# Inverse norms spread by 32-row tiles into the four score banks, with new loop orders on four engines

## The chip, the cores and the metric

The kernel runs on 8 cores of one Trainium2 chip. Each core works on its own 2 of the 16 sequences, with no traffic between cores. The metric is the device time of the slowest core in microseconds (us), lower is better. The kernel before has a median of 468.45 us over 3 runs (466.53 to 469.22).

Five engines work side by side on a core, each through its own instruction list in strict order: PE (TensorE, matrix products), DVE (VectorE), ACT (ScalarE), POOL (GpSimd) and SP, which here only issues DMAs. They wait for one another with counting semaphores; `done["kn"]`, for instance, counts units whose keys are normalised. An instruction that waits holds up everything behind it on its engine.

## The reference, cut to what matters

A gated block of four parts runs over x of shape 16 x 128 x 128: a cross attention with a state-space filter, a mixture of 8 experts, a second cross attention, and at the end six layers of local attention with a gated feed-forward network. Only the last part is touched:

```python
for i in range(DEPTH):                       # DEPTH = 6
    x = attn_layer(shift_tokens(x), Wqkv[i], q_scale[i], k_scale[i], Wo[i]) + x
    x = ffn_layer(shift_tokens(x), ln_g[i], ln_b[i], W1[i], b1[i], W2[i], b2[i]) + x

def attn_layer(x, Wqkv, qs, ksc, Wo):        # 16 heads of 64, 128 tokens
    q, k, v = jnp.split(x @ Wqkv, 3, -1)
    q = l2norm(q) * qs                       # divided by its own norm, per head and token
    k = l2norm(k) * ksc
    q, k = rotated(q), rotated(k)            # rotary tables, with a scale per position
    out = local_attention(q, k, v)           # softmax over a band of 32 tokens
    return out @ Wo                          # heads put side by side again

def ffn_layer(x, ...):
    xn = (x - mean) / sqrt(var + 1e-05) * g + b
    a, gate = jnp.split(xn @ W1 + b1, 2, -1)
    return a * gelu(gate) @ W2 + b2
```

The norm of a query or key is the root of a sum of 64 squares. The kernel works out all 16 heads x 2 inverse norms at once as a 128 x 128 tile, and multiplies the rotated q and k by them.

## The kernel before, in words

**Units.** The last part is 12 units: unit n is layer n // 2 of sequence n % 2. Unit n + 2 needs the output of unit n, and the two sequences take turns, so that a loop over h holds parts of up to four units at once: `new` = h, `mid` = h - 1, `old` = h - 2 and `late` = h - 3. Each of PE, DVE, ACT and POOL has such a loop, for h from 3 to 14, with the first units written out ahead of it. The order in each is written by hand; no planner is behind it.

**One unit.** In this order: `x_out_turned` (ACT) copies the turned input to SBUF; `rows_of(n, x, half)` (PE) makes queries (x = 0) and keys (x = 1) in two halves each, in the two banks of pC; `squared` (ACT) writes their squares; `multiplied` (DVE) multiplies each by two rotary tables; `turned` (POOL) adds the two products; `squares_summed` (PE) adds the squares per head; `norms_inverted` (DVE) takes an inverse root in 11 small instructions, of which the second, L1646, and the rest read and write SBUF; `values` (PE) makes v in two halves in the banks of pC. Then come the steps that the change is about. `query_norms_spread` and `key_norms_spread` (PE, L1079 and L1071) multiply the tile of inverse norms with 0/1 matrices `query_heads` and `key_heads`, four products of 128 x 128 x 128 each, so that each norm stands beside the rows of its head; the results lie in pC bank 1 and pC bank 0. `queries_normed` and `keys_normed` (DVE, L1664 and L1672) multiply q and k by them. `scores` (PE, L1001 and L1007) puts the band mask and q times k in four banks, pA and pB, four heads each, in products of 32 rows of which four run at once. `maxima` (DVE), `exps` (ACT), `sums_inverted` (DVE), `probs` (POOL) and `probs_turned` (PE) make the softmax in four groups g of four heads; `probs_turned_out` (ACT) copies each turned group to SBUF; `outputs` (PE) multiplies with v, `attended_out` (ACT) copies, `projected` (PE) multiplies with Wo, `attended` (DVE) adds x. Then the feed-forward network: `shifted` (PE), `moments_out` (DVE), `root_of_variance` (POOL), `normed` (DVE), `normed_turned` (PE), `normed_out` (DVE), `gate_up` and `linear_up` (PE), `gelus` (ACT), `gated` (DVE), `down_turned` (PE), whose result is the input of unit n + 2 already turned, and `down` (PE) with `x_out` (DVE), which gives it upright.

**What sets the order.** In the loop of before PE goes: last transposes of unit `late`, outputs, both projections, values 1, shifted, values 0, both spreads, normed_turned, residual, gate_up, linear_up, scores of `old`, down_turned, down, then the rows of `mid` with three groups of transposes between them, and the sum of squares. The pC banks are shared by rows, squares' sums, values, spreads and the turned input, which is why `next_residual` and `rows_of` wait for `qn` and `kn`. `later_tables` and `layer_tables` (POOL, L618) make the rotary tables of a layer.

## Time and profile before

The three timed runs gave 466.53, 469.22 and 468.45 us. The profiled execution is one more; the profile shows its span on each core, from the first to the last instruction, and gives no time around it.

| what | value |
|---|---|
| span of the profiled execution, slowest core (core 2) | 464.2 us |
| spans of the 8 cores | 462.0 to 464.2 us |
| median of the three runs less that span | 4.25 us |
| PE busy | 360.8 us, 78% |
| DVE busy | 291.1 us, 63% |
| ACT busy | 259.8 us, 56% |
| POOL busy | 180.7 us, 39% |
| share of PE in the chain that ended last | 50% |

A row of the timeline reads: start, duration, engine, line of the kernel, operation, output <- input, shape, count, and in square brackets the idle time of the engine before it with its releaser. Rows of equal instructions that follow one another are merged. An fp32 product on PE leaves two records, so that 4 products count as x8.

### The profile page before, as it was taken

The page shows a single profiled execution, that of the slowest core. Times are in us where ns is not written, and L with a number is a line of the kernel's source. Part 1 is how long each engine was busy: PE and PEld are TensorE (multiplying, and loading weights), DVE is VectorE, ACT ScalarE, POOL GpSimd, SP SyncE. Part 2 cuts the span into 40 slices and gives each one's busy share as a digit, 9 for nine tenths or more (in the row PEclk, how much of TensorE's full clock was granted, in tenths as well). Part 3 has the DMA queues.
Part 4 walks back from the last instruction along what each step waited for, and adds up shares of the span by engine and source line. Part 5 has one row for each costly group of instructions (what it writes and reads, how often), then busy time and mean ns, then how long its engine had stood idle before and what let it go on. Part 6 is the DMA issues. An engine that isn't in the chain of part 4 may idle for free.

```text
span 464.2 us, 10423 instructions; the slowest of 8 cores (462.0 to 464.2 us)
## 1 busy us (share of the span) xinstructions
PE 360.8 (78%) x3788; PEld 293.2 (63%) x3788; DVE 291.1 (63%) x744; ACT 259.8 (56%) x808; POOL 180.7 (39%) x191
## 2 busy tenths in 40 slices
PE   0041964598978688988898989898989899898784
PEld 0020832598776467876776777786777777677563
DVE  0888677534646878685757676666666666666612
ACT  5923111165753437584848584848576666666660
POOL 0028001335062405277545454453635162525330
PEclk9999999999999799999999999999999999999976
DMA  6996000000004100000700060005200330000000
GB/s 131 307 331 230 3 1 0 0 1 3 0 2 159 74 4 0 2 1 3 232 2 1 1 222 14 1 1 166 70 1 1 112 123 2 1 2 1 1 1 13
DMA packets 4310, 25.81 MB, mean 56 GB/s; under 512 B 955, under 2 KB 2212, under 8 KB 3236
## 3 DMA queue, kind: packets, MB, share of 16 engines
q1 hardware_dynamic: 4260, 25.14, 16.9%
q8 instruction: 31, 0.51, 0.4%
q14 instruction: 19, 0.16, 0.1%
HBM read 25.01 MB, written 0.13 MB: 54 GB/s over the span
## 4 chain that ended last, share of the span: by engine, by line
PE 50%; issue 20%; ACT 10%; POOL 10%; DVE 8%; DMA 1%; POOLq 0%; SPq 0%; DVEq 0%; ACTq 0%
PE pD L1107 5%; PE pA L1007 5%; PE pD L1100 4%; ACT arena L1321 4%; PE pC L1053 4%; POOL arena L644 3%; POOL arena L639 3%; PE pC L1046 3%; DVE arena L1637 3%; PE pC L1071 3%; PE pC L1062 2%; PE pD L983 2%; PE pC L1079 2%; PE pD L1032 2%; PE pD L990 2%
## 5 line engine op out<-in xcount | busy, mean ns | idle before, releaser
L644 POOL TENSOR_TENSOR arena<-arena,rsum 128x512 f32<-128x512 f32 x48 | 49.6, 1042 | 93.7 <-DVE rsum L1714 93.6
L1637 DVE TENSOR_TENSOR arena<-pC,tables 128x1024 f32<-128x1024 f32 x48 | 58.6, 1224 | 19.0 <-ACT arena L1314 18.8
L639 POOL TENSOR_TENSOR arena<-arena 128x512 f32<-128x512 f32 x48 | 60.9, 1273 | 12.7 <-DVE arena L1637 12.7
L1046 PE MATMUL pC<-xsT,WL 128*128 128x128 f32 x384 | 50.4, 280 | 10.7 <-DVE arena L1637 9.0
L1046 PEld LDWEIGHTS pC<-xsT,WL 128*128 128x128 f32 x384 | 45.6, 191 | 15.5 <-issue 14.8
L1321 ACT ACTIVATE arena<-pB,nm 128x128 f32<-128x128 f32 x96 | 34.9, 413 | 2.1 <-DVE nm L1702 2.0
L1321 ACT ACTIVATE arena<-pA,nm 128x128 f32<-128x128 f32 x96 | 34.3, 394 | 0.0
L1283 ACT COPY arena<-pC 128x512 f32<-128x512 f32 x24 | 14.1, 586 | 34.9 <-PE pC L1053 34.9
L1314 ACT ACTIVATE arena<-pC 128x512 f32<-128x512 f32 x48 | 30.6, 640 | 4.4 <-PE pC L1046 3.7
L1702 DVE TENSOR_REDUCE nm<-pB 128x4 f32<-128x512 f32 x24 | 16.4, 686 | 24.1 <-PE pB L1007 24.1
L1053 PE MATMUL pC<-WL,xsT 128*128 128x512 f32 x48 | 26.2, 628 | 3.8 <-DVE arena L1637 3.8
L755 PE MATMUL pA<-ident_sb,XD 128*128 128x128 f32 x2 | 0.9, 447 | 36.4 <-DVE XD L175 26.9
L651 POOL TENSOR_TENSOR x_attended_b<-x_attended,B 128x128 f32<-128x128 f32 x12 | 5.4, 454 | 52.3 <-DVE x_attended L1721 52.3
L1007 PEld LDWEIGHTS pA<-arena 32*128 32x128 f32 x384 | 22.4, 186 | 5.1 <-issue 5.1
L1007 PE MATMUL pB<-arena 32*128 32x128 f32 x384 | 24.6, 276 | 0.0
L1007 PE MATMUL pA<-arena 32*128 32x128 f32 x384 | 24.6, 276 | 0.0
L1100 PE MATMUL pD<-arena 128*64 128x128 f32 x384 | 24.6, 283 | 0.0
L1107 PE MATMUL pD<-WL,arena 128*128 128x128 f32 x192 | 24.6, 281 | 0.0
L1295 ACT ACTIVATE gate<-pD,LC 128x128 f32<-128x128 f32 x36 | 10.6, 365 | 24.3 <-PE pD L983 24.3
L1321 ACT ACTIVATION_READ_ACCUMULATOR arena<-pB,nm 128x1 f32 x96 | 24.2, 252 | 0.0
L755 PEld LDWEIGHTS pA<-ident_sb,XD 128*128 128x128 f32 x2 | 0.4, 182 | 37.2 <-issue 37.2
L1107 PEld LDWEIGHTS pD<-WL,arena 128*128 128x128 f32 x192 | 22.3, 191 | 2.1 <-ACT arena L1335 1.9
(322 smaller groups left out, 973.8 us busy)
## 6 DMA issues: line engine op xcount, KB each, us to landing
WL<-w_l SPq DMA_DIRECT2D x6, 2624.0 KB, 10.6
arena<-mw SPq DMA_DIRECT2D x1, 2048.0 KB, 14.7
WL<-mw SPq DMA_DIRECT2D x1, 2048.0 KB, 21.5
W<-w SPq DMA_DIRECT2D x1, 972.0 KB
R<-r SPq DMA_DIRECT2D x1, 840.0 KB, 11.4
W<-w SPq DMA_DIRECT2D x1, 568.0 KB, 12.6
rope_sb<-rope SPq DMA_DIRECT2D x1, 384.0 KB
B<-l_b SPq DMA_DIRECT2D x1, 384.0 KB
```

Source lines behind the costliest of these rows:

```text
L639: pool.tensor_tensor(r[:, 4 * x + 1 + half, :], r[:, 4 * x + 1 + half, :], r[:, 4 * x + 3 * (1 - half), :], ALU.add).then_inc(done[f"{name ...
L644: pool.tensor_tensor(prob[:, 4 * g:4 * g + 4, :], prob[:, 4 * g:4 * g + 4, :], rsum[:, in_group(g)].unsqueeze(2).to_broadcast([T, 4, T]), ...
L1007: ins = pe.matmul(group(g)[:, 128 * c:128 * c + 128], r[at, 1 + half, c, :], r[at, 5 + half, c, :], start=False, stop=(c == 3 and half == ...
L1046: ins = pe.matmul(bank[name][:, 128 * c:128 * c + 128], weight(n, W_QKV + x * INNER + 512 * half + 128 * c, 128), xsT[:], start=True, stop ...
L1053: pe.matmul(bank[f"v{j}"], xsT[:], weight(n, W_QKV + 2 * INNER + 512 * j, 512), start=True, stop=True).then_inc(done[f"v{j}"], 1)
L1100: ins = pe.matmul(bank[f"O{j}"][o:o + E, at:at + T], v[:, n % 2, E * h:E * h + E], probT[:, h, :], start=True, stop=True)
L1107: ins = pe.matmul(bank["y"], oT[:, c, :], weight(n, W_O + D * c, D), start=(c == 0), stop=(c == 7))
L1283: act.copy(v[:, n % 2, eight(j)], bank[f"v{j}"]).then_inc(done[f"vo{j}"], 1)
L1314: act.activation(sq[:, 2 * x + half, :], bank[name[0] + name[1]], ACT.Square).then_inc(done[name[0] + "sq" + name[1]], 1)
L1321: ins = act.activation(prob[:, h, :], group(g)[:, 128 * (h % 4):128 * (h % 4) + 128], ACT.Exp, bias=nm[:, h:h + 1], accum_out=psums[:, h:h ...
L1637: dve.tensor_tensor(out_, src, tab, ALU.mult).then_inc(done[f"{name}m{b}"], 1)
L1702: dve.tensor_reduce(nm[:, in_group(g)], chunks(group(g)), AX.X, ALU.max, negate=True).then_inc(done[f"neg{g}"], 1)
```

## The change

The two spreads become one function, `norms_spread`. From unit 1 on each product reads only the 32 rows that hold its own norms, as a tile of 32 rows, and writes to another bank: chunk c goes to score bank c, the queries' to columns 0 to 127 and the keys' to columns 128 to 255. Unit 0 keeps the full-height products and the pC banks. The new function waits until the four groups of the unit before are copied out of the score banks. `queries_normed` waits for the keys' spread too. The loop orders of PE, ACT, DVE and POOL are rewritten; the first units are written out up to h = 3, and the loops start at h = 4. The arithmetic is the same.

```diff
-        pA = ctx.enter_context(nc.psum_tensor("pA", [128, 2, 512], F32))
-        pB = ctx.enter_context(nc.psum_tensor("pB", [128, 2, 512], F32))
+        pAB = ctx.enter_context(nc.psum_tensor("pAB", [128, 4, 512], F32))
+        pA, pB = pAB[:, 0:2, :], pAB[:, 2:4, :]
...
-"kr": pC[:, 0, :], "qr": pC[:, 1, :]
+"qr": pAB[:, :, 0:T], "kr": pAB[:, :, T:2 * T]
...
             def next_turned(n):
                 pe.wait_ge(V5e.sem, V5e.at("xn", n))
+                pe.wait_ge(done["vo1"], n)
                 pe.wait_ge(done["qn"], n)
-                pe.wait_ge(done["vo1"], n)
...
             def rows_of(n, x, half):
                 elif half == 0:
-                    pe.wait_ge(done["kn"], n)
+                    pe.wait_ge(done["vo0"], n)
+                    pe.wait_ge(done["kn"], min(n, 1))
...
+            def norms_spread(n):
                 pe.wait_ge(done["newt"], n + 1)
+                if n == 0:
+                    pe.wait_ge(done["vo0"], 1)
+                    pe.wait_ge(done["vo1"], 1)
+                for g in range(4):
+                    pe.wait_ge(done[f"p{g}"], n)
+                for name, heads in (("qr", query_heads), ("kr", key_heads)):
+                    for c in range(4):
+                        if n:
+                            at = slice(32 * c, 32 * c + 32)
+                            ins = pe.matmul(spread(n, name)[:, c, :], heads[at, c, :], rnT[at, :], start=True, stop=True, tile_position=(32 * c, 0), skip_group_check=True)
+                        else:
+                            ins = pe.matmul(spread(n, name)[:, c, :], heads[:, c, :], rnT[:], start=True, stop=True)
+                    ins.then_inc(done[name], 1)
...
             def next_residual(n):
                 if n + B < UNITS:
-                    pe.wait_ge(done["qn"], n + B)
                     pe.wait_ge(done["vo1"], n + B)
...
             def queries_normed(n):
-                dve.wait_ge(done["qr"], n + 1)
+                dve.wait_ge(done["kr"], n + 1)
...
-                q = turns_of[n % 2][:, 1:3, :]
-                dve.tensor_tensor(q, q, bank["qr"].unsqueeze(1).to_broadcast([128, 2, 4 * T]), ALU.mult).then_inc(done["qn"], 1)
+                q = turns_of[n % 2][:, 1:3, :].rearrange("p k (c t) -> p k c t", t=T)
+                dve.tensor_tensor(q, q, spread(n, "qr").unsqueeze(1).to_broadcast([128, 2, 4, T]), ALU.mult).then_inc(done["qn"], 1)
```

The new order of one turn of each loop, from h = 4 on (n is `late` = h - 3, n+1 is `old`, n+2 is `mid`, n+3 is `new`):

```text
PE    projected(n,1) shifted(n) norms_spread(n+1) values(n+1,1) values(n+1,0) normed_turned(n) next_residual(n) gate_up(n)
      scores(n+1) linear_up(n) down_turned(n) rows_of(n+2,0,1) down(n) rows_of(n+2,0,0) probs_turned(n+1,1) rows_of(n+2,1,1)
      probs_turned(n+1,3) rows_of(n+2,1,0) probs_turned(n+1,2) probs_turned(n+1,0) squares_summed(n+2)
      outputs(n+1,0) outputs(n+1,1) projected(n+1,0)
ACT   values_out(n,0) exps(n,1) x_out_turned(n+1) exps(n,3) squared(n+1,0,1) exps(n,2) squared(n+1,0,0) exps(n,0)
      squared(n+1,1,1) probs_turned_out(n,1) squared(n+1,1,0) probs_turned_out(n,3) (n,2) (n,0) attended_out(n,0) (n,1)
      values_out(n+1,1) gelus(n) gelu_table exp_table
DVE   normed_out(n) keys_normed(n+1) maxima(n+1,1) gated(n) maxima(n+1,3) (n+1,2) sums_inverted(n+1,1) maxima(n+1,0) x_out(n)
      sums_inverted(n+1,3) multiplied(n+2,0,1) sums_inverted(n+1,2) multiplied(n+2,0,0) sums_inverted(n+1,0)
      multiplied(n+2,1,1) multiplied(n+2,1,0) norms_inverted(n+2) attended(n+1) moments_out(n+1) queries_normed(n+2) normed(n+1)
POOL  root_of_variance(n+1) turned(n+2,1,1) attended_kept(n+1) later_tables probs(n+2,1) (n+2,3) (n+2,2) (n+2,0)
      turned(n+3,0,0) turned(n+3,0,1) turned(n+3,1,0)
```

The first units are written out anew as well. The parts that the prediction speaks of (unchanged lines have no sign):

```diff
 PE
             squares_summed(0)
+            values(0, 1)
             x1_probs_turned(1, 0)
-            values(0, 1)
             x1_probs_turned(1, 1)
-            query_norms_spread(0)
-            key_norms_spread(0)
+            norms_spread(0)
...
             probs_turned(0, 1)
             probs_turned(0, 0)
             probs_turned(0, 2)
+            probs_turned(0, 3)
             squares_summed(1)
 ACT
+            x_out_turned(1)
+            squared(1, 0, 1)
+            exps(0, 1)
+            exps(0, 3)
+            exps(0, 2)
+            squared(1, 0, 0)
+            exps(0, 0)
+            squared(1, 1, 1)
+            probs_turned_out(0, 1)
+            squared(1, 1, 0)
 DVE
+            keys_normed(0)
             queries_normed(0)
-            keys_normed(0)
             x1_out(1)
...
             maxima(0, 2)
             maxima(0, 3)
             maxima(0, 0)
             maxima(0, 1)
...
+            maxima(1, 1)
+            gated(0)
+            maxima(1, 3)
+            maxima(1, 2)
+            maxima(1, 0)
+            sums_inverted(1, 1)
+            sums_inverted(1, 3)
+            sums_inverted(1, 2)
+            multiplied(2, 0, 1)
+            sums_inverted(1, 0)
+            multiplied(2, 0, 0)
 POOL
             x1_root(1)
+            layer_tables(1, 1)
...
             probs(1, 2)
-            layer_tables(1, 1)
             probs(1, 1)
```

## Rows read from the trace of the kernel before

**Rows 1.** Stretches: from, to, length, then busy us and instructions per engine, PE clock.
```profile
204.80:230.30 25.50, 22.32 (x258) 18.21 (x258) 17.45 (x36) 16.27 (x53) 17.12 (x18) 1.00 0.33 105
230.30:254.50 24.20, 21.97 (x258) 18.12 (x257) 16.26 (x36) 16.16 (x52) 11.87 (x13) 1.00 0.01 4
423.80:464.20 40.40, 28.12 (x250) 22.86 (x248) 14.60 (x42) 17.65 (x53) 8.95 (x11) 0.80 0.02 4
```
**Rows 2.** Timeline of one middle unit: from the spreads to the first maxima.
```profile
309.12 1.05 PE L1079 MATMUL pC<-rnT,query_heads_sb 128*128 128x128 f32 x8
309.79 0.41 DVE L1678 TENSOR_SCALAR xn<-pD,mv 128x128 f32<-128x128 f32 x1 [0.68 <-POOL mv L657]
310.21 1.22 DVE L1664 TENSOR_TENSOR arena<-arena,pC 128x1024 f32<-128x1024 f32 x1
311.35 0.40 DVE L1685 TENSOR_SCALAR xnT<-pD,LC 128x128 f32<-128x128 f32 x1
311.67 1.21 DVE L1672 TENSOR_TENSOR arena<-arena,pC 128x1024 f32<-128x1024 f32 x1
313.35 0.59 PE L1001 MATMUL pA<-band_sb,identb_sb 128*128 128x512 bf16 x2
313.55 0.87 DVE L1695 SCALAR_TENSOR_TENSOR mT<-pD,LC,gate 128x128 f32<-128x128 f32 x3 [0.66 <-PE pD L990]
316.44 0.69 DVE L1702 TENSOR_REDUCE nm<-pB 128x4 f32<-128x512 f32 x1 [2.02 <-PE pB L1007]
```
**Rows 3.** Timeline of the same unit: exponentials, rows and products.
```profile
317.23 0.27 ACT L1306 COPY xsT<-pC 128x128 f32<-128x128 f32 x1 [1.87 <-PE pC L1025]
317.39 0.37 ACT L1321 ACTIVATE arena<-pB,nm 128x128 f32<-128x128 f32 x1
319.47 0.36 ACT L1321 ACTIVATE arena<-pA,nm 128x128 f32<-128x128 f32 x1
320.84 0.62 ACT L1314 ACTIVATE arena<-pC 128x512 f32<-128x512 f32 x1
321.26 1.04 POOL L644 TENSOR_TENSOR arena<-arena,rsum 128x512 f32<-128x512 f32 x1 [1.02 <-DVE rsum L1714]
321.31 0.40 ACT L1321 ACTIVATE arena<-pA,nm 128x128 f32<-128x128 f32 x1
321.55 1.23 DVE L1637 TENSOR_TENSOR arena<-pC,tables 128x1024 f32<-128x1024 f32 x1 [0.37 <-ACT arena L1314]
322.89 0.97 PEld L1046 LDWEIGHTS pC<-xsT,WL 128*128 128x128 f32 x8 [0.92 <-issue]
```
**Rows 4.** Timeline: from the last transposes ahead of the squares to the moments.
```profile
325.18 0.66 PE L1086 MATMUL pA<-ident_sb,arena 128*128 128x128 f32 x4 [0.70 <-POOL arena L644]
325.77 1.08 PE L1062 MATMUL pC<-arena,heads_sum_sb 128*32 128x128 f32 x32
326.92 0.29 DVE L1644 TENSOR_SCALAR ss<-pC 128x128 f32<-128x128 f32 x1 [0.37 <-PE pC L1062]
327.37 1.97 PE L1100 MATMUL pD<-arena 128*64 128x128 f32 x32
331.35 0.29 DVE L1721 TENSOR_TENSOR x_attended<-pD,XD 128x128 f32<-128x128 f32 x1 [0.94 <-PE pD L1107]
332.60 0.30 DVE L1726 BATCH_NORM_STATS2 stats<-pD 128x6 f32<-128x128 f32 x1 [0.96 <-PE pD L1114]
```
**Rows 5.** Timeline of the first units on DVE: maxima of unit 0, sum of unit 1.
```profile
171.19 1.29 DVE L1702 TENSOR_REDUCE nm<-pB 128x4 f32<-128x512 f32 x2 [1.41 <-PE pB L1007]
180.86 0.29 DVE L1644 TENSOR_SCALAR ss<-pC 128x128 f32<-128x128 f32 x1
```
**Rows 6.** A stretch of PE alone in the last unit: busy, records, clock.
```profile
442.00:444.00 2.00, 1.37 (x5) 0.50 0.01 4
```
**Rows 7.** Timeline of unit 1: the second step of the inverse root, beside POOL.
```profile
181.18 1.14 DVE L1646 TENSOR_SCALAR rnT<-ss 128x128 int32<-128x128 int32 x1
180.97 1.27 POOL L639 TENSOR_TENSOR arena<-arena 128x512 f32<-128x512 f32 x1 [0.21 <-DVE arena L1637]
```

More of the change, by code:

```diff
@@ L1256, in _ @@
                     gate_up(late)
-                    linear_up(late)
                 if old < UNITS:
@@ L2267, in _ @@
                 if old < UNITS:
-                    normed_out(old)
-                if mid < UNITS:
-                    keys_normed(mid)
+                    normed(old)
             dve.wait_ge(done["x"], UNITS)
```

208 lines of the change are left out of this document (128 added, 80 removed).

## The prediction

> **What bounds the kernel now.** I read the spans, then the middle of the run in stretches, then the chain of waits, then the timeline of one unit. From the third unit on the kernel repeats itself: a unit takes 24.2 us, with PE busy 21.97, DVE 16.26 and ACT 16.16 of it [rows 1]. So no engine is full, and the unit is a ring of waits through all of them. PE is solid from the last transposes at 325.18 until the rows of the next unit; then, between the first exponential (317.39) and the last transposes, the ring goes over ACT, DVE and POOL [rows 3, 4]. Ahead of the third unit one interval is longer, 25.5 us, and after the last sum of squares (423.8) come 40.4 us in which nothing repeats [rows 1]. The question is how long the new ring is, and what the new start costs.
>
> **The ring of before, from P.** P is the last group of transposes ahead of the squares, 325.18. Squares start at P + 0.59, the clamp at 1.74, the outputs at 2.19, `attended` at 6.17 (call it A), the moments 1.25 behind A [rows 4]. In the same measure, one unit of 24.2 earlier, `normed` starts at 8.81, queries_normed 9.23, normed_out 10.37, keys_normed 10.69, the scores' band 12.37, the first maximum 15.46 [rows 2]; xsT 16.25, the first exponential 16.41, and P again at 24.2 [rows 3].
>
> **The spread itself.** Removed per unit: two times 8 records, the first 8 taking 1.05 us [rows 2]; both fill some 1.9 us of PE on the path. Added: 16 records in 32-row tiles. If four run at once as the scores' do, four times 0.12 = 0.5 us, with a wait for the other tiling 0.7; if they don't overlap, 1.9 as before. I take 0.7, because the scores of before have 32 such products (4 chunks, 2 halves, 4 groups), 64 records, in the 3.09 us from band to maximum [rows 2], which only fits with overlap. The DVE reads of a tile over four banks I cost at the 1.22 and 1.21 of the reads of one bank [rows 2]; nothing in the trace reads four banks, and 0.3 us more or less for each is my bound. Also gone is the wait of `next_residual` for the queries.
>
> The Trainium skill, in TensorEngine Tiling (Array Packing), section Key Properties, says that a change of the tiling mode drains TensorE. The change adds two such passages per unit. By rows 4, four transposes of 0.11 and the passage to the tiles of the squares take 0.59, so a passage is near 0.15; taken as full drains of a product's 0.27 it would be 0.5 a unit, most of it in PE's idle time ahead of `normed`.
>
> **The new ring.** The list of PE has no third transposes between squares and outputs, but the copies on ACT end later.
> - P to outputs: squares give P + 0.59 + 1.01 = 1.60. The outputs need the copy of group 0, the last of three behind the last square, each 0.5 apart. That square starts near P - 0.18 (below), so copies start at 0.29, 0.78, 1.27 and the last ends at 1.9. Outputs at P + 1.95, 0.24 earlier than before.
> - Outputs to A: the same work, 3.98 [rows 4]. A = P + 5.94. The inverse root ends 3.5 behind the clamp, P + 5.24, 0.7 ahead of A.
> - A to moments: values no longer stand between, so 0.97 instead of 1.25. The three small moments end at A + 1.7. The spread on PE starts near A + 0.9 and is done at A + 1.65: hidden.
> - DVE: queries_normed at A + 1.75 (pitch 1.14), normed at 2.89 (0.41), xn turned on PE 0.37 behind, held 0.1 by the values, normed_out at 3.8, keys_normed 0.32 later at 4.12 and done at 5.33 [rows 2]. Scores' band at A + 5.49, or P + 11.43, 0.94 earlier than before.
> - First maximum 3.09 later, A + 8.58; first exponential 0.73 later, A + 9.31.
> - `gated` now stands behind that maximum, and `linear_up` behind the scores: it starts at A + 9.42, in thirds of 0.29, and down_turned ends at A + 10.8, where before it had nothing to wait for. xsT at A + 10.85 (P + 16.8, 0.55 later than before), but one group of exponentials, 1.38 (319.47 to 320.84), has gone ahead of it [rows 3].
> - ACT from there is full: second group 11.01 (0.16 behind the copy, as 317.39 behind 317.23), a square 0.47, third group, next square at A + 14.24 [rows 3]. On DVE `x_out` and a sum hold the first product until 13.5, which is no limit.
> - From that square (s): product s + 0.71 to 1.94, last rows at s + 2.05, last square on ACT at s + 3.25 [rows 3]. The last group of exponentials ends at s + 1.85, POOL starts 0.42 behind (320.84 to 321.26) and takes 1.04, so transposes at s + 3.36 [rows 3]. PE is held by the rows and one group until s + 3.43. Hence P' = A + 17.67 = P + 23.6.
>
> The ring is 23.6 us against 24.2: 0.6 less per unit. What is late next is ACT, with no gap from its second group on. PE's saved 1.2 us become idle time. Eight middle units: -4.7. My bounds for the ring are 23.1 (outputs not held by the copy and no hold by `gated`) and 24.1.
>
> **The start.** Unit 0's maxima keep the order 2, 3, 0, 1, and from 171.19 two take 1.29 [rows 5]. ACT now begins with group 1, the last: 2.5 us later. Three groups then stand ahead of the square that frees the queries' bank, instead of two (1.4 more). DVE's keys-first order and its wait for the last full-height product hold `x1_out(1)` 0.7. All four transposes come ahead of the squares of unit 1. I get squares at 183.75, a clamp at 184.95 against 180.86 [rows 5], and A 4 us later. In unit 1, `sums_inverted(1, 2)` stands ahead of the first product and `sums_inverted(1, 0)` ahead of the second, each waiting for exponentials: 2.3 us more than the ring. The clamp of unit 2 comes at 211.25 against 204.75 [rows 1]: +6.5. Then the interval of 25.5 is gone, since POOL makes its tables where it is idle: -2.15 up to the clamp of unit 3.
>
> PE's clock adds to this. In the last unit, with 5 records in 2 us, it is granted 0.50, the level of 1.2 GHz [rows 6]. In the new start PE has nearly nothing between 176.5 and 180.5. If it falls there, about 3 us of transposes, squares and outputs take double time, of which 1.5 is on the path; if not, nothing. I take +1.0.
>
> **The end.** From clamp to scores 9.68 us instead of 10.6: -0.85. The last outputs now wait for the copy of the last group, which before they did not: +0.65.
>
> **Sum.** 6.5 + 1.0 - 2.15 - 4.7 - 0.85 + 0.65 = +0.45. On the profiled span: 464.2 + 0.4 = 464.6; with the 4.25 us by which the median lies above that span, 468.9 us. POOL's tables from unit 3 on, 1.8 us each, fall in POOL's idle time; were that gone, each would cost up to 1.8 in eight units.
>
> **Rivals.**
> - The ring closes faster, at 23.1: the steps of my walk that are waits for a copy or for `gated` vanish, and nine units give 0.5 more each, with a start without the fall of the clock. 468.9 - 4.5 - 1.0 = 463.4; over 0.5% faster from 2 us on. For it: each of these is a near tie. Against: ACT alone needs four groups, four squares, copies. Chance 0.31.
> - The port that DVE and POOL share. In unit 1 the second step of the inverse root took 1.14 us while POOL's `turned` ran to 182.24, and ended just behind it [rows 7]. In the new order POOL does three `turned` in a row after its last product, at P - 0.1, 1.15 and 2.4, and L1646 is due at P + 2.07. It waits until 2.4, which A hides. Were it 0.3 later, it would wait for the third, until 3.65: the root ends at P + 6.8, 0.9 behind the due time of `attended`, 9 times: +8, 477 us. The point is whether POOL's third starts before L1646. The rule is in the Trainium skill, SBUF — State Buffer, section Who interferes with whom: whichever engine issues first has the shared pair for its whole instruction. The row agrees. Chance 0.12.
> - The new start costs more than I have, as PE stays at 1.2 GHz through unit 1's feed-forward part, or the ring is 23.9: +3, 472 us. For it: PE's idle stretches, [rows 6]. Chance 0.15.
> - The tiles don't overlap, so that the change doesn't do what it says: the spread is done at A + 2.9, queries_normed 1.2 later, ring 24.8: 480 us. Chance 0.03.
>
> **How the numbers follow.** The forecast itself, with its own range of 466.5 to 471, has 0.39. A difference of 0.5% (2.3 us) is about what a measurement of this kernel tells from none. Faster by that: 0.31 and a little of the forecast's low side, 0.33. Slower: 0.12 + 0.15 + 0.03, 0.30, less what of the third stays below 470.8, 0.29. Same: 0.38. For 8 in 10 the range takes in most of the fast rival and the slower start: 463.0 to 474.5.
>
> **What would show it.** Middle units 23.6 apart by the clamps; `attended` at P + 5.9; kn's end 0.1 ahead of the band; ACT without a gap from the second group to the last square; PE idle near 1 us behind linear_up; L1646 near 0.55 instead of 0.23 us; the clamp of unit 2 near 211 and of unit 3 near 234.5; a clock under 1.00 around 180 to 186. The prediction is wrong if the middle units take under 23.2 or over 24.1, or if the clamp of unit 2 stands before 208.

## The result and the profile after

The changed kernel takes 477.23 us (median of 4) against 467.86 before: a ratio of 1.020, 95% interval 1.016 to 1.023. One of the four runs, 503.81, was disturbed on one half of the chip; the other three (475.70 to 478.51) have a median of 475.94, and the experiments are held against that. The forecast was 468.9 in a range of 463.0 to 474.5. The profiled execution has a span of 473.4 us where 464.65 was expected, 8.75 us more.

The clamp of each unit cuts the span in five. `0-1` is the time from the clamp of unit 0 to that of unit 1; each row is the slowest core of its profile. The lower kernels are those of the experiments. The row of the forecast is without its +1.0 us for PE's clock, which it gave to no one interval.

| kernel | 0-1 | 1-2 | 2-3 | 3-11 | 11-end | time us |
|---|---|---|---|---|---|---|
| before | 21.33 | 23.88 | 25.41 | 193.53 | 40.52 | 467.86 |
| forecast for after | 25.4 | 26.3 | 23.25 | 188.8 | 40.3 | 468.9 |
| after | 29.84 | 28.39 | 23.50 | 192.53 | 40.07 | 477.23 |
| e1_tiles_only | 21.33 | 23.67 | 25.42 | 191.90 | 41.23 | 467.00 |
| e2_full_height | 29.68 | 29.45 | 24.65 | 201.26 | 43.34 | 489.24 |
| e3_start | 23.19 | 24.68 | 23.94 | 192.02 | 41.93 | 467.05 |
| e4_newt_first | 27.64 | 28.84 | 23.61 | 189.88 | 41.87 | 474.11 |
| e5_start_newt | 23.15 | 24.84 | 23.57 | 188.95 | 41.55 | 463.16 |
| e6_warm | 25.19 | 27.30 | 26.50 | 192.42 | 40.11 | 475.03 |
| e7_unit1_order | 29.84 | 24.76 | 27.19 | 192.75 | 40.16 | 476.32 |
| e8_unit0_order | 22.93 | 27.24 | 26.46 | 192.56 | 40.27 | 470.35 |
| e10_unit1_newt | 29.83 | 24.73 | 24.51 | 189.46 | 39.84 | 471.16 |
| e11_unit0_newt | 21.21 | 28.74 | 23.25 | 189.62 | 40.25 | 466.19 |
| e13_warm_end | 23.18 | 24.68 | 23.58 | 189.28 | 36.54 | 458.38 |
| e14_warm_both | 21.70 | 24.76 | 23.58 | 188.92 | 36.40 | 457.10 |

So the miss of 8.75 is the start, 5.8 us over the forecast (with its 1.0 for the clock) between the clamps of units 0 and 3, and the middle, 3.7 in its eight units; the rest, -0.7, is the head and the end. The kernel lost 11.1 us in its start and won back 1.0 in the middle. (The other seven cores of after took 79.1 to 80.3 us for the start instead of 81.73, and the eight of before 70.3 to 72.4, so the two profiled cores show the loss at its largest.)

Stretches of after on core 3 (from, to, length, busy us and instructions per engine, PE clock, DMA share, GB/s), to hold against [rows 1]:

```profile
159.07:240.80 81.73, 66.33 (x730) 54.27 (x730) 50.25 (x102) 44.02 (x148) 32.00 (x34) 0.89 0.06 21
265.18:289.24 24.06, 21.17 (x255) 16.82 (x255) 17.08 (x37) 15.96 (x53) 11.89 (x13) 1.00 0.19 68
433.33:473.40 40.07, 27.71 (x246) 21.64 (x246) 15.75 (x42) 17.40 (x54) 9.22 (x11) 0.80 0.01 4
```

The unit of after that answers to [rows 2, 4] (core 3; start, us, engine, line, operation, count, idle before with its releaser):

```profile
311.36 3.75 POOL L645 TENSOR_TENSOR arena<-arena 128x512 f32<-128x512 f32 x3
313.21 0.29 DVE L1705 TENSOR_SCALAR ss<-pC 128x128 f32<-128x128 f32 x1
313.41 1.97 PE L1113 MATMUL pD<-arena 128*64 128x128 f32 x32 [0.26 <-ACT arena L1370]
313.54 0.42 DVE L1707 TENSOR_SCALAR rnT<-ss 128x128 int32<-128x128 int32 x1
314.00 1.26 DVE L1710 TENSOR_TENSOR rh<-rnT 128x128 f32<-128x128 f32 x1
317.79 0.28 DVE L1782 TENSOR_TENSOR x_attended<-pD,XD 128x128 f32<-128x128 f32 x1
318.71 0.50 PE L1090 MATMUL pAB<-rnT,query_heads_sb 32*128 32x128 f32 x8
318.82 0.30 DVE L1787 BATCH_NORM_STATS2 stats<-pD 128x6 f32<-128x128 f32 x1 [0.75 <-PE pD L1127]
319.04 0.40 PE L1090 MATMUL pAB<-rnT,key_heads_sb 32*128 32x128 f32 x8
319.51 1.22 DVE L1725 TENSOR_TENSOR arena<-arena,pAB 128x1024 f32<-128x1024 f32 x1
320.14 1.27 POOL L645 TENSOR_TENSOR arena<-arena 128x512 f32<-128x512 f32 x1
321.83 1.21 DVE L1733 TENSOR_TENSOR arena<-arena,pAB 128x1024 f32<-128x1024 f32 x1
323.25 1.02 PE L1012 MATMUL pAB<-band_sb,identb_sb 128*128 128x512 bf16 x4
326.34 0.69 DVE L1763 TENSOR_REDUCE nm<-pAB 128x4 f32<-128x512 f32 x1 [3.29 <-PE pAB L1018]
```

P (0.59 ahead of the squares, which start at 312.07) is 311.48 here. The outputs stand at P + 1.93, the forecast was 1.95. The three sums of POOL in a row run from 311.36 to 315.11. L1710, the first multiplication of the root, takes 1.26 us where its later two take 0.29, and ends 0.15 behind the third sum. The root ends at 317.87, and `attended` stands at P + 6.31 instead of 5.94. From there all is as walked: moments A + 1.03, queries A + 1.72, keys A + 4.04, band A + 5.46, first maximum A + 8.55, next P at A + 17.65.

The start of after, PE alone (from, to, length, busy, clock, DMA share, GB/s):

```profile
169.00:175.00 6.00, 5.44 (x76) 0.72 0.00 1
175.00:181.00 6.00, 2.73 (x23) 0.97 0.01 3
181.00:187.00 6.00, 4.43 (x21) 0.50 0.00 0
209.00:213.00 4.00, 2.86 (x19) 0.80 0.01 4
213.00:215.00 2.00, 2.00 (x12) 0.55 0.00 0
```

And three of PE's groups there, from the timeline:

```profile
182.57 2.04 PE L1058 MATMUL pC<-xsT,WL 128*128 128x128 f32 x8 [3.64 <-DVE arena L1698]
184.40 3.43 PE L1099 MATMUL pAB<-ident_sb,arena 128*128 128x128 f32 x16
187.76 1.08 PE L1074 MATMUL pC<-arena,heads_sum_sb 128*32 128x128 f32 x32
```

PE stands idle 3.64 us for a product of DVE, and the rows and transposes behind it run at 0.50, the level of 1.2 GHz: 2.04 us for four products that take 1.13 in a middle unit, 3.43 for four groups of transposes that take 2.12 in e6.

### The profile page after: what moved, and what is told of

Same layout as the page of the kernel before. It is cut to its first block, busy times and chain, and to the rows that moved or that the text cites. A ratio compares the mean times of both kernels' runs of the same rounds, so it can differ in the third digit from the quotient of the medians.

```text
span 472.4 us, 10431 instructions; the slowest of 8 cores (469.5 to 473.4 us)
## 1 busy us (share of the span) xinstructions
PE 355.9 (75%) x3788; PEld 282.3 (60%) x3788; DVE 299.0 (63%) x744; ACT 258.3 (55%) x809; POOL 180.8 (38%) x191
## 4 chain that ended last, share of the span: by engine, by line
issue 38%; PE 20%; POOL 20%; ACT 11%; DVE 9%; DMA 1%; SPq 0%; POOLq 0%; ACTq 0%; DVEq 0%
POOL arena L645 9%; ACT arena L1362 6%; PE pAB L1018 5%; POOL arena L650 4%; PE pAB L1012 3%; POOL tables L624 2%; PE pD L994 2%; PE pC L1058 2%; DVE nm L1763 2%; DVE arena L1698 2%; DVE tables L1801 1%; PE pAB L922 1%; ACT arena L1433 1%; POOL x_attended_b L657 1%; PE pD L1043 1%
## 5 line engine op out<-in xcount | busy, mean ns | idle before, releaser
L1362 ACT ACTIVATE arena<-pAB,nm 128x128 f32<-128x128 f32 x192 | 68.5, 390 | 10.7 <-DVE nm L1763 10.6
L1058 PE MATMUL pC<-xsT,WL 128*128 128x128 f32 x384 | 54.1, 287 | 16.4 <-DVE arena L1698 10.6
L1058 PEld LDWEIGHTS pC<-xsT,WL 128*128 128x128 f32 x384 | 47.6, 196 | 23.8 <-issue 20.2
L1763 DVE TENSOR_REDUCE nm<-pAB 128x4 f32<-128x512 f32 x48 | 31.4, 679 | 39.4 <-PE pAB L1018 39.4
L1362 ACT ACTIVATION_READ_ACCUMULATOR arena<-pAB,nm 128x1 f32 x192 | 44.1, 230 | 0.0
L1099 PE MATMUL pAB<-ident_sb,arena 128*128 128x128 f32 x192 | 29.0, 289 | 2.9 <-POOL arena L650 2.9
L1370 ACT COPY arena<-pAB 128x512 f32<-128x512 f32 x48 | 26.7, 616 | 5.6 <-PE pAB L1099 5.6
L1018 PEld LDWEIGHTS pAB<-arena 32*128 32x128 f32 x768 | 23.2, 192 | 5.5 <-issue 5.5
L1113 PEld LDWEIGHTS pD<-arena 128*64 128x64 f32 x384 | 22.3, 144 | 6.9 <-ACT arena L1370 6.9
L1099 PEld LDWEIGHTS pAB<-ident_sb,arena 128*128 128x128 f32 x192 | 23.9, 151 | 4.0 <-POOL arena L650 4.0
L1018 PE MATMUL pAB<-arena 32*128 32x128 f32 x768 | 25.5, 281 | 0.0
L1376 ACT COPY arena<-pD 128x512 f32<-128x512 f32 x24 | 14.1, 586 | 19.5 <-PE pD L1113 19.5
```

Of the source, the lines that this page charges most:

```text
L1018: ins = pe.matmul(group(g)[:, 128 * c:128 * c + 128], r[at, 1 + half, c, :], r[at, 5 + half, c, :], start=False, stop=(c == 3 and half == ...
L1058: ins = pe.matmul(bank[name][:, 128 * c:128 * c + 128], weight(n, W_QKV + x * INNER + 512 * half + 128 * c, 128), xsT[:], start=True, stop ...
L1099: ins = pe.transpose(group(g)[:, 128 * i:128 * i + 128], prob[:, 4 * g + i, :], ident[:])
L1113: ins = pe.matmul(bank[f"O{j}"][o:o + E, at:at + T], v[:, n % 2, E * h:E * h + E], probT[:, h, :], start=True, stop=True)
L1362: ins = act.activation(prob[:, h, :], group(g)[:, 128 * (h % 4):128 * (h % 4) + 128], ACT.Exp, bias=nm[:, h:h + 1], accum_out=psums[:, h:h ...
L1370: act.copy(probT[:, 4 * g:4 * g + 4, :], chunks(group(g))).then_inc(done[f"p{g}"], 1)
```

## The experiments

**The tiles without the new order, and the reverse.** First the kernel before with nothing but the spread altered.

```diff
-                    query_norms_spread(old)
-                    key_norms_spread(old)
+                    norms_spread(old)      # 32-row tiles, into the score banks; loop orders as before
```

> The kernel before with nothing changed but the spread: 32-row tiles into the score banks, both spreads where they stood, and the waits that go with it. All loop orders are those of before. Theory: PE loses 1.2 us per unit of its own work, but between xn and the end of the keys DVE is back to back (310.20 to 312.88), so a middle unit shortens only by 0.1 to 0.4 us, 24.2 to 24.1-23.8, and the time by 1 to 4 us, ratio 0.991 to 0.998. Rival A: all of PE's saving is on the ring: 1.2 us per unit, ratio 0.975. Rival B: the reads over four banks or the change of tiling cost more than is saved: a ratio over 1.002, with queries_normed and keys_normed over 1.22 us each or the spread over 0.7 us.

Measured 467.00 us, ratio 0.999 (0.998 to 1.001). The middle units fall from 24.19 to 23.99, within what was expected, but the gain of 1 to 4 us in the time is not seen; what the middle gives (1.6) is smaller than what the cores of one profile differ by in their ends (38.7 to 41.3). Its start intervals are those of before to 0.2. So the new spread costs nothing that these runs show, reads over four banks included.

Then the changed kernel with full-height products in the new place:

```diff
-    at = slice(32 * c, 32 * c + 32)
-    ins = pe.matmul(spread(n, name)[:, c, :], heads[at, c, :], rnT[at, :], ..., tile_position=(32 * c, 0), ...)
+    ins = pe.matmul(spread(n, name)[:, c, :], heads[:, c, :], rnT[:], ...)
```

> The changed kernel with one part undone: the inverse norms are spread by full-height products, as before, but still into the four score banks and in the new order. Theory: the tiling itself is worth nothing in this order, since the spread lies under the moments and the three small operations that follow `attended`. Per unit, 16 records then take about 2.1 us instead of 0.9 on TensorE. The spread would end near A + 3.1 rather than A + 1.8, so `queries_normed`, which waits for it, comes about 1.2 later at A + 3.0, and with it `normed`, the keys and the scores: the unit grows from 24.0 by up to 1.2, to 25.1, and the time from 477 to 488 (eleven units by 1.0). Rival: the spread is hidden wholly, as the root ends ahead of `attended` or something else holds the keys; then the unit stays at 24.0 and the time at 477. In between, if only the keys' side is late, 0.5 a unit, 482.

Measured 489.24 us, ratio 1.048 (1.046 to 1.050); the theory's 488 held. One unit of it:

```profile
322.27 0.28 DVE L1781 TENSOR_TENSOR x_attended<-pD,XD 128x128 f32<-128x128 f32 x1
323.11 1.11 PE L1089 MATMUL pAB<-rnT,query_heads_sb 128*128 128x128 f32 x8
324.05 1.06 PE L1089 MATMUL pAB<-rnT,key_heads_sb 128*128 128x128 f32 x8
325.15 1.22 DVE L1724 TENSOR_TENSOR arena<-arena,pAB 128x1024 f32<-128x1024 f32 x1 [1.14 <-PE pAB L1089]
```

`queries_normed` waits 1.14 us for the keys' spread and starts at A + 2.88 instead of A + 1.72; the unit is 25.09. The narrow tiles are worth 0.2 us a unit in the old order and 1.1 in the new, which has put the spread where only the three small moments hide it. The forecast's 0.7 us for both spreads holds: from 318.71 to the values at 319.37. The Trainium skill, TensorEngine Tiling (Array Packing), Key Properties, has a change of mode drain TensorE: here the tiles start 0.31 behind the start of the moments' last products and the full-height ones 0.23, so this passage costs at most 0.1 us more than one without a change of mode.

**The start alone.** The changed kernel, its first three units in the loop's order (the loops then begin a unit earlier, GpSimd's two). With that GpSimd also makes its rotary tables at another place: `later_tables` of unit h - 2 in turn h of the loop, where after makes those of unit h, and none right ahead of unit 2's sums:

```diff
-            maxima(0, 2)            # DVE, and likewise exps, probs, transposes
-            maxima(0, 3)
-            maxima(0, 0)
-            maxima(0, 1)
-            multiplied(1, 0, 1)
-            sums_inverted(0, 2)
+            maxima(0, 1)
+            maxima(0, 3)
+            maxima(0, 2)
+            maxima(0, 0)
+            sums_inverted(0, 1)
+            multiplied(1, 0, 1)
...
-            for h in range(4, UNITS + 3):
+            for h in range(3, UNITS + 3):
...
-                if new < 2 * (DEPTH - 2):       # GpSimd
-                    later_tables(new)
+                later_tables(old)
```

> The changed kernel with the start of the kernel before: the second values behind the first x1 transposes, queries before keys in unit 0, exponentials of unit 0 in turn with the squares of unit 1 and the last transposes behind the squares' sum; from unit 1 on the orders of the loop. Theory (the loss is in the start): the clamp of unit 3 stands 81.7 us behind that of unit 0 in the changed kernel and 70.6 in the one before; here I expect 69 to 71, so 10 to 12 us less than the changed kernel, ratio to the kernel before 0.994 to 0.999. Rival (the loss is in the loop, and the start only shows it first): clamp 3 improves by under 5 us and the ratio stays over 1.008.

Measured 467.05 us, ratio 0.998 (0.996 to 0.9995). The start takes 71.81 us instead of 81.73, and the clock is 1.00 from 195 to 241. The middle is as in after, 24.0. The written-out start of after, then, is worth the whole slowdown: with it mended the kernel is where before was, or 0.2% below. Two things stay open: what in the start costs, and why the middle is not 23.6.

**The middle: GpSimd's third sum.** The changed kernel with one wait added, which moves an instruction of POOL behind the root:

```diff
                     turned(new, 0, 1)
+                    pool.wait_ge(done["newt"], new + 1)
                     turned(new, 1, 0)
```

> The changed kernel with one wait more, on POOL: its third sum of a unit (turned(n, 1, 0)) waits for the end of the inverse root of that unit, from unit 4 on, so that it cannot run beside it. Theory (DVE's inverse root is held up by POOL's sums): the second instruction of the root falls from 1.26 to 0.29 us, the root ends 1 us earlier, x_attended starts 0.4 us earlier behind the outputs (4.38 to 3.98), and a middle unit takes 23.6 instead of 24.0 us: ratio to the kernel before 1.012, 3 us under the changed kernel. Rival (x_attended waits for PE and ACT): the root is shorter, the unit stays 24.0, ratio 1.020.

Measured 474.11 us, ratio 1.014 (1.012 to 1.016; 1.012 was expected), and all but two of the middle units take 23.6 to 23.7. The middle gains 2.65 us and the time 1.8, as the end of its profiled core is longer (41.87; 39.7 to 42.1 over the cores):

```profile
310.22 2.52 POOL L645 TENSOR_TENSOR arena<-arena 128x512 f32<-128x512 f32 x2
312.07 0.29 DVE L1706 TENSOR_SCALAR ss<-pC 128x128 f32<-128x128 f32 x1
312.40 0.42 DVE L1708 TENSOR_SCALAR rnT<-ss 128x128 int32<-128x128 int32 x1
312.85 0.29 DVE L1711 TENSOR_TENSOR rh<-rnT 128x128 f32<-128x128 f32 x1
315.83 1.27 POOL L645 TENSOR_TENSOR arena<-arena 128x512 f32<-128x512 f32 x1 [3.10 <-DVE rnT L1715]
316.25 0.29 DVE L1783 TENSOR_TENSOR x_attended<-pD,XD 128x128 f32<-128x128 f32 x1 [0.49 <-PE pD L1121]
```

Only two sums stand beside the root. The bit step still waits for the second (0.42 instead of 0.23), the multiplication is back at 0.29, and `attended` is released by PE, as it was before the change. The third sum costs nothing at its new place.

**Both.** The new start and that wait together:

> The spread and the order of the loop as changed, with two edits: the first three units take their softmax and products in the order that the loop has (so the loop can begin a unit earlier), and GpSimd's third sum of a unit waits for the inverse root instead of standing beside it. Theory: the two losses of the change are separate and add. The start then costs what it did with the new start alone (clamp of unit 3 near 231.1, against 240.8 changed and 230.15 before), and the middle units take 23.6 instead of 23.95, as they did where only the third sum was held back. That is 0.35 in eight or nine units, so 467.05 - 3 = 464 us, a ratio to before of 0.992 to 0.994. Rival: the 23.6 appeared only because the slow start there had put ScalarE or GpSimd into another phase; then the middle stays at 23.95 and the time at 467. A second rival: held back, the third sum delays `queries_normed` in the early units, where GpSimd also makes tables; then the clamps of units 1 to 3 come 0.5 or more later each and the gain is 1 us or less.

Measured 463.16 us, ratio 0.991 (0.989 to 0.993): faster than before. The middle takes 188.95 us, forecast 188.8, and DVE's busy time in a unit is back at 16.19 us. The two losses add, as the theory had it: the start is that of e3 and the middle at least as short as that of e4; neither rival holds. The same group of the root in the two kernels (line, operation, count, busy us and mean ns), after and then this one:

```profile
L1710 DVE TENSOR_TENSOR rh<-rnT 128x128 f32<-128x128 f32 x36 | 19.7, 547 | 1.2
```

```profile
L1662 DVE TENSOR_TENSOR rh<-rnT 128x128 f32<-128x128 f32 x36 | 11.5, 319 | 1.2
```

The mean hides it: 36 instructions, three in each root, of which only the first is held; 8.2 us over the run.

**The start: the granted clock.** The changed kernel with products without use in PE's waits of unit 1's start, nothing reordered:

```diff
             scores(0)                       # one more ahead of this
             ...
+            kept_busy(1)
             rows_of(1, 1, 1)
+            kept_busy(4)
             rows_of(1, 1, 0)
```

> The changed kernel with 6 more products of 128 x 128 x 512 on PE that nobody reads, in its idle stretches of the start: one ahead of scores(0), one ahead of rows_of(1, 1, 1), four ahead of rows_of(1, 1, 0). Theory (part of the start's loss is PE at 1.2 GHz): the granted clock is 1.00 from 169 to 173 and from 179 to 187, where it was 0.50; the scores of unit 0 take 3.1 instead of 4.6 us and the clamp of unit 1 comes 3 to 4 us earlier behind that of unit 0 (29.8 to 26-27): ratio 1.012. Rival (waits alone): clock up or not, clamp 1 moves under 1 us.

Measured 475.03 us, ratio 1.017 (1.015 to 1.019), where 1.012 was expected. PE's clock in it, on the slowest core:

```profile
163.00:169.00 6.00, 5.14 (x62) 1.00 0.01 3
169.00:175.00 6.00, 5.34 (x87) 1.00 0.01 1
175.00:181.00 6.00, 5.66 (x23) 1.00 0.00 0
181.00:187.00 6.00, 5.08 (x71) 1.00 0.01 3
```

The interval 0-1 falls from 29.84 to 25.19, where the walk without a clock gave 25.4. So the order was priced rightly, and between these two profiled cores the clock took 4.65 us, not 1.0. (Over the cores the interval is 27.2 to 29.8 in after and 24.7 to 26.6 here; the five at 26.2 and more were still granted 0.92 to 0.99 from 163 to 175. Against the best here the clock took 2.5 us at the least.) But of the 5.7 us by which 0-1 and 1-2 fell on this core, 3.0 were given back: the interval 2-3 rose from 23.50 to 26.50, since PE now stood idle at another place, waiting for `attended`, and was granted 0.64 and 0.50 from 219 to 223. On the other seven cores the clock fell in unit 1 instead (0.79 from 205 to 213): there 1-2 stayed at 28.7 to 29.0 and 2-3 at 23.5 to 23.8.

**Unit 0's order alone, unit 1's order alone.**

```diff
# e8: the orders of unit 0 (maxima, exps, sums, probs, products, transposes, queries before keys) as in e3
# e7: those of unit 1 as the loop has them:
-            probs(1, 2)
             probs(1, 1)
+            probs(1, 3)
+            probs(1, 2)
             probs(1, 0)
-            probs(1, 3)
```

> The changed kernel with the order of unit 0 alone altered to that of the loop (maxima 1, 3, 2, 0, exponentials, reciprocals, sums, products and transposes likewise, and queries before keys), unit 1 and the rest as changed. Theory: clamp of unit 1 minus clamp of unit 0 is 29.84 as changed, because group 1 is taken last by the maxima but wanted first by ScalarE, and because TensorE then idles and its granted clock is 0.50 for unit 1's rows, transposes and squares. With the order of the loop the interval falls to about 22.5, as it was where the whole start was altered (22.5 to 23.2), and the clock there stays at 1.00; the interval to the clamp of unit 2 keeps the part that belongs to unit 1's own order: 26.3, against 28.39. Time: 477.2 - 7 to 9 = 468 to 470. Rival: unit 0's order is worth only its own 2.5 to 4 us and the clock falls anyway (it is the tables or the last transposes that leave TensorE idle); then the interval is 26 and the time 473.

Measured 470.35 us, ratio 1.006 (1.004 to 1.008). As the theory says, 0-1 falls by 6.9, to 22.93. But 2-3 rises by 3.0 on this core, so that clamp 3 comes 5.1 us earlier behind clamp 0, and the time falls by 5.6. (On three of its eight cores 0-1 is 21.0 to 21.2, and e6's best is 24.7: compared so, at the better clock of each, the order by itself is worth 3.7.)

> The changed kernel with the order of unit 1 alone altered to that of the loop (GpSimd's products 1, 3, 2, 0, VectorE's reciprocals and `x_out` between the products of unit 2 as the loop has them, rows and transposes likewise). Theory: what unit 1's order costs is 2.3 us between the clamps of units 1 and 2, as the first two products of unit 2 no longer stand behind the reciprocals of groups 2 and 0. The interval is 28.39 as changed; it falls to 26 and the time from 477.2 to 475. Rival: the interval is long because unit 0's lateness and the low granted clock run into it (it was 27.30 with the clock kept at 1.00); then it stays at 28 and the time at 477. A further possibility: the two orders cost nothing apart and only together, the interval shrinks by 2.3 but the next grows by as much; the clamp of unit 3 tells.

Measured 476.32 us, ratio 1.021 (1.018 to 1.024), not to be told from after. The interval 1-2 falls by 3.6 and 2-3 rises by 3.7, the third possibility. The profile shows what takes it back:

```profile
213.57 3.78 POOL L645 TENSOR_TENSOR arena<-arena 128x512 f32<-128x512 f32 x3
213.93 1.00 DVE L1707 TENSOR_SCALAR rnT<-ss 128x128 int32<-128x128 int32 x1
214.96 1.26 DVE L1710 TENSOR_TENSOR rh<-rnT 128x128 f32<-128x128 f32 x1
216.26 1.25 DVE L1712 SCALAR_TENSOR_TENSOR rh<-rh,ss 128x128 f32<-128x128 f32 x1
219.71 0.28 DVE L1782 TENSOR_TENSOR x_attended<-pD,XD 128x128 f32<-128x128 f32 x1
220.04 0.43 PE L1126 MATMUL pD<-x_attended,shift_sb 128*128 128x64 f32 x2 [2.30 <-DVE x_attended L1782]
221.29 3.57 PE L1065 MATMUL pC<-WL,xsT 128*128 128x512 f32 x4
```

and in stretches (all engines, the PE clock third from the end):

```profile
221.00:223.00 2.00, 2.00 (x19) 0.86 (x12) 1.90 (x5) 0.00 (x0) 1.48 (x2) 0.64 0.00 0
```

Three steps of the root in turn, each held to the end of one sum of POOL: 1.00, 1.26, 1.25 us for 0.23, 0.29, 0.29. The root is late by 2.7 us and `attended` by 1.9 (5.91 behind the outputs instead of 3.98), PE is idle 2.30 us for it, its clock falls, and the values, 1.98 us in a middle unit, take 3.57.

**The wait added to each of these.**

> The changed kernel with unit 1's order altered to that of the loop, and from unit 2 on GpSimd's third sum waiting for the inverse root. Where only unit 1's order was altered, the clamp of unit 2 came 3.7 earlier (213.60) but that of unit 3 at the same 240.79. Theory: what ate the gain was the root and then the clock. There the sums of GpSimd began at 213.57, beside the root, and held three steps of it (1.00, 1.26 and 1.25 us, where 0.23, 0.29 and 0.29 are free); `attended` came 1.0 to 2.5 late, TensorE sat idle 2.30 us ahead of the moments, was granted 0.64 and 0.51 from 221 to 225 and took 3.57 us for the values instead of 1.98. With the third sum behind the root only the step under the first two sums can be held: `attended` near 217.8 instead of 219.71, TensorE idle under 1 us, clock 1.00, the clamp of unit 3 near 237.5, and units of 23.6 from there. Time: 477.2 - 3.4 - 8 times 0.4 = 470.6. Rival: the clamp of unit 3 is fixed at 240.8 by something that neither order moves (a table of GpSimd, the weights of the layer); then only the ring gains, 474.0. Second rival: the clock falls anyway, as it does where TensorE has little to do in the moments of an early unit; then the clamp comes at 239 and the time is 472.

Measured 471.16 us, ratio 1.007 (1.004 to 1.009). From the clamp of unit 0 to that of unit 3 it takes 79.07 us instead of 81.79 in e7 (78.5 expected). So the clamp of unit 3 is not fixed by something else. The clock fell behind the idle stretch on four of its eight cores all the same, and there 2-3 is 26.1 to 26.2 instead of 24.5.

> The changed kernel with unit 0's order altered to that of the loop, and from unit 2 on GpSimd's third sum waiting for the inverse root; unit 1's order stays as changed. With unit 0's order alone the intervals from clamp 0 were 22.93, 27.24 and 26.46, and TensorE was granted 0.75 and 0.65 from 213 to 219. Theory: the third interval is long for the held root and the clock behind it; it falls to 23.6, and the second keeps what unit 1's order costs (27.2). Clamp of unit 3 near 232.2, units of 23.6 from there, time 470.35 - 2.9 - 8 times 0.4 = 464.3. Rival: the third interval is long because unit 1's late softmax is paid back there whatever the root does; then it stays at 26.4, clamp 3 at 235, and the time is 467.2.

Measured 466.19 us, ratio 0.996 (0.994 to 0.9985), between the theory and the rival. The interval 2-3 is 23.25, as the theory has it, on all eight cores. But 1-2 is 28.74, not 27.2: PE's clock fell in unit 1 now (0.73 from 203 to 209), and clock 1.00 at that place was what had made 27.24 of it in e8. (There three cores had that; the five others were granted 0.79 to 0.80 from 203 to 211 and have 28.8 to 28.9.)

**The clock by itself, at the end.** To e5, products without use in PE's waits of the last unit:

```diff
+            def kept_busy(n, times=1):
+                if n == UNITS - 1:
+                    pe.wait_ge(done["vo0"], UNITS)
+                    for _ in range(times):
+                        pe.matmul(pC[:, 0, 0:2 * T], ident[:], key_heads[:, 0:2, :]..., start=True, stop=True)
...
                     shifted(late)
+                    kept_busy(late, 3)
...
                     probs_turned(old, 3)
+                    kept_busy(old)
```

> The kernel with both losses mended (the start in the loop's order, the third sum behind the root), and products without use (two records of 128x256 each) in TensorE's waits of the last unit: behind the last feed-forward products, between the four groups of transposes, behind the shifted sums, behind the last `linear_up`. It tells what the granted clock costs by itself where nothing else changes. Without them TensorE is granted 0.63 at 436 us, 0.50 from 438 to 446 and 0.50 to 0.55 from 450 on; four transposes take 1.12 us instead of 0.66, the outputs 3.68 instead of 1.97, the projection 2.88 instead of 2.05, the three feed-forward steps 1.62, 1.49 and 1.65 instead of 0.94 each. Theory (the clock falls where TensorE has stood idle for most of some us, and those steps are all on the path): 0.5 + 1.7 + 0.8 + 0.7 + 0.7 and 0.2 for a transpose, less what the added products are in the way: the stretch from the last clamp to the end goes from 41.5 to 37.5 us and the time from 463.2 to 459, ratio 0.982. Rival: the clock falls whatever TensorE does there, since something else of the chip sets it; then the added products cost up to 1 us, 464. Second rival: the clock stays up but the chain is held by ScalarE and VectorE; then half the gain, 461.

Measured 458.38 us, ratio 0.980 (0.978 to 0.982). PE's clock in two stretches of e5, and its last outputs and projection:

```profile
436.00:438.00 2.00, 1.51 (x8) 0.63 0.01 4
438.00:440.00 2.00, 1.52 (x6) 0.50 0.00 0
```

```profile
441.39 3.68 PE L1089 MATMUL pD<-arena 128*64 128x128 f32 x32 [0.68 <-ACT arena L1322]
445.00 2.88 PE L1096 MATMUL pD<-WL,arena 128*128 128x128 f32 x16
```

The same of the kernel with the added products:

```profile
436.00:438.00 2.00, 2.00 (x12) 1.00 0.01 4
438.00:440.00 2.00, 1.38 (x9) 1.00 0.00 0
```

```profile
441.16 1.97 PE L1089 MATMUL pD<-arena 128*64 128x128 f32 x32 [0.24 <-ACT arena L1335]
443.06 2.05 PE L1096 MATMUL pD<-WL,arena 128*128 128x128 f32 x16
```

The end takes 36.54 us instead of 41.55 (over the cores 36.4 to 36.6 instead of 39.3 to 39.8 on five and 41.5 to 41.7 on three). Nothing else changed but that PE was kept from standing idle, so the low grant there comes from PE's own idle stretches, and 3 to 5 us of the path from the low grant.

> As the last one, and with products without use also in the first wait of TensorE that the profile shows ahead of unit 0's squares: six between the last rows of unit 0 and its first values (TensorE idle there from 151.5 to 155.3 us), two behind the squares. Theory: the granted clock of 0.50 from 157 to 163 us comes from that idle stretch; with it gone, the 32 products of the squares take 1.08 us instead of 1.71, the eight transposes 1.2 instead of 1.99, the second values 1.0 instead of 1.91. Part of this is on the path to unit 0's scores: the interval from the clamp of unit 0 to that of unit 1 shrinks from 23.2 to about 21.7 and clamp 0 comes 0.5 earlier; time 458.4 - 2 = 456.4, ratio 0.976. Rival: the chain there goes over VectorE and GpSimd (both busy 1.9 of 2 us at 155 to 159), so the clock rises and the time stays within 0.5 of 458.4.

Measured 457.10 us, ratio 0.978 (0.977 to 0.980), whose interval overlaps the last one's. The clock is 1.00 from 140 to 165 and 0-1 is 21.7 as expected. But clamp 0 did not come earlier (158.4 to 160.0 over the cores, 157.9 to 159.6 in e13), and the eight spans are the same, 453.7 to 455.4 against 454.0 to 455.6. Whether this edit gains anything is not settled by these runs. The best kernel is thus one of these two, some 2% faster than before and 4% faster than the change.

## Why the prediction was wrong, step by step

Right, within 0.1 us: the cost of the spread and where it lies, the reads over four banks, the outputs at P + 1.95, every step from `attended` to the next P, the ring of 23.6 (e4 and e5 run it), the wait of the last outputs (0.68). The end, 40.07 for 40.3, is in part luck: from its clamp to its scores the last unit took 10.04 us where it took 10.55 before, a gain of 0.5 and not of 0.85 (the prediction's own 10.6 less 9.68 would be 0.92), and in e4, whose last unit has the same lists, the cores spread from 39.7 to 42.1.

**The inverse root, "P + 5.24, 0.7 ahead of A": the step that failed in the middle.** The rival of the shared port had the cause, put it on the wrong instruction and priced it wrongly. It asked whether POOL's third sum (P + 2.4) starts before the bit step L1707 (P + 2.07), found that it does not, and took the case as met. The bit step behaved as foreseen, held to the end of the second sum. But that made the *next* step, L1710, issue at P + 2.52, 0.16 behind the third sum's start, and it was held for all of it: 0.97 us. With 0.19 from the bit step the root came 1.15 late, where 0.7 were to spare. `attended` came 0.37 late in each unit, 3.0 of the 3.7 us that the middle missed of its 4.7. Of the rest, 0.4 lies in the first interval of the middle (24.38 us; 24.05 in e3) and 0.3 in the fifth (24.27, and still 23.87 in e5); no run here shows why. The forecast should have walked every step of the root against every sum, not the first one alone: where one instruction ends a hold, the one behind it is released just as the next sum starts. That the time came out at the 477 us of this rival is chance: it had 8 us in the ring, the ring lost 3.7, and the rest is the start.

The rule from the Trainium skill (SBUF — State Buffer, Who interferes with whom) is that VectorE shares a port pair with GpSimd: an instruction with two inputs in SBUF needs it, one with a single SBUF input outside the 2-port modes does not, and whoever issues first keeps it. The rows agree for the steps of the root, held to the end of a sum each time, and for L1725, which has one input in SBUF and one in PSUM and takes 1.22 us beside POOL's sum at 320.14. The bit step has a single input and is held as well (1.00 us in e7); the same section of the Trainium skill counts such operations among those with a 2-port mode.

**"PE's clock adds to this; I take +1.0": mis-sized.** It was 4.65 us between the clamps of units 0 and 1 from the profiled core of after to that of e6, and 2.5 or more on the other cores, held against the best of e6; all eight of after are granted only 0.50 to 0.81 from 181 to 187. I counted 3 us of work at double time, half of it on the path. In fact PE idled 3.64 us, and all behind it was on the path: rows + 0.9, transposes + 1.3; and the clock had fallen once before, from 169 to 175 (0.72), under unit 0's scores, which I did not foresee: from band to first maximum they took 4.6 us where unit 0 of before took 3.1. These three make 3.7 of the 4.65.

**"Each waiting for exponentials: 2.3 us more than the ring": near right for the order, with 1.8 us missed beside it.** The interval 1-2 is 28.39 instead of 26.3. With the clock at 1.00 it is 27.24 to 27.30 (e6, e8), so 1.1 of the miss is clock (0.80 and 0.55 from 209 to 215). In the loop's order it is 24.7 to 24.8 (e3, e5): the order costs 2.6 where 2.3 was taken, and 0.7 is that the forecast added to a unit of 24.0, which this interval is in none of the orders tried with the new spread in its new place.

**"Then the interval of 25.5 is gone, since POOL makes its tables where it is idle": right in size,** 23.50, but not for good. The tables (L624, 1.83 us) stand right ahead of the three sums of unit 2, and there POOL is idle only while unit 2 is late. In after the sums begin 2.6 us ahead of the clamp; on the profiled cores of e6 and e8, where unit 2 comes forward, 0.9 ahead, and in e7 with it:

```profile
211.78 1.83 POOL L624 TENSOR_SCALAR tables<-rope_sb,LC 128x256 f32<-128x256 f32 x2
```

They then run beside the root, PE stands idle, its clock falls, and the interval is 26.5 to 27.2. In e3 unit 2 comes forward the most and the third sum is not held back either, but no table stands there: the sums begin 1.9 ahead of the clamp, as in a middle unit, and 2-3 is 23.94 on all eight cores. So the rows lay the gain given back in e6, e7 and e8 to the place of the tables ahead of the sums; no run moved the tables alone, so it is read from them and not shown. The line above is from e7 (clamp at 213.60), this one from e3 (clamp at 207.21):

```profile
205.35 3.75 POOL L645 TENSOR_TENSOR arena<-arena 128x512 f32<-128x512 f32 x3
```

The range failed with the start: a dearer one, +3, stood among the rivals with 0.15, though the profile of before already showed the clock at 0.50 in the last unit [rows 6] and the new order made PE's waits longer in two units.

## What to carry to other kernels

When a change moves an engine's instructions beside another engine's chain, walk the whole chain against them: with a shared port the delay is paid by the instruction that issues last, and a hold passes on to the next one. An engine's busy time that grows while its work does not is the sign of it. And where the profile shows the granted clock under 1.00, price every idle stretch of PE that the new order makes by the work right behind it, at up to twice its time. Here the order of the first units was worth 8.9 us (e3) and products without use in the waits of the last unit 4.8 (e13); the change itself, with its two losses mended, is worth some 4 (e5).

## What the runs showed of the hardware that I had not expected

- Three VectorE operations in turn, 0.23 to 0.29 us when free, each waited for the end of one GpSimd sum of 1.26 us (e7): the inverse root lost 2.7 us to three sums.
- Eight cores with one list of instructions differ in their granted clock in the start: in e5 three cores have 0-1 at 21.0 to 21.3 us and are granted 0.74 to 1.00 from 161 to 163, and five have 22.9 to 23.2 us and 0.50. A faster start on one path can even cost: e8's cores with the clock at 1.00 in unit 1 need 53.7 us from clamp 1 to clamp 3 and those where it fell there 52.4, since the first then meet the held root.
- In PE's waits of the last unit, eleven products without use took the clock from 0.50 to 1.00 and 3 to 5 us from the path; they themselves cost nothing that can be seen.
